# Transposed scores ahead of natural scores in the slots of the first attention layer

**Profiler page.** One profiled execution on the slowest core, in us unless ns is written; L12 is line 12 of the kernel. 1 busy time (PEld: TensorE's weight loads), 2 busy tenths in 40 slices (PEclk: granted clock), 3 DMA queues, 4 the chain that ended last, 5 costly groups with the idle time before them and its releaser, 6 DMA issues. The chain is left out here.

```text
span 1509.9 us, 23242 instructions
## 1 busy us (share of the span) xinstructions
PE 1241.9 (82%) x7077; PEld 709.4 (47%) x7098; DVE 803.3 (53%) x2230; ACT 511.1 (34%) x1019; POOL 338.0 (22%) x533
## 2 busy tenths in 40 slices
PE   5279999999985999999999957898840899999960
PEld 4146666666652444444444423454420456566530
DVE  2267676676635776667666435544650333444352
ACT  2025555555561233223322213333410333333310
POOL 2333333333100000000000023323217700070025
PEclk9989999999996999999999977656965899999985
DMA  7866445444309400000000001111001211131112
GB/s 187 210 197 182 96 105 120 97 107 114 82 3 248 172 1 1 1 0 0 1 0 0 0 22 45 31 27 34 25 2 52 84 42 36 38 85 47 38 60 73
DMA packets 106171, 100.60 MB, mean 67 GB/s; under 512 B 16160, under 2 KB 99104, under 8 KB 103584
## 3 DMA queue, kind: packets, MB, share of 16 engines
q1 hardware_dynamic: 101984, 91.08, 23.5%
q0 software_dynamic: 4096, 8.40, 1.9%
HBM read 50.02 MB, written 41.94 MB: 61 GB/s over the span
## 5 line engine op out<-in xcount | busy, mean ns | idle before, releaser
L842 ACT ACTIVATE region<-bank 128x512 f32<-128x512 f32 x136 | 81.2, 597 | 237.5 <-PE bank L1580 237.4
L808 ACT ACTIVATE region<-bank 128x512 f32<-128x512 f32 x256 | 139.2, 596 | 63.0 <-PE bank L1447 62.5
L1182 DVE TENSOR_TENSOR region<-region,bank 128x512 f32<-128x512 f32 x136 | 93.4, 687 | 112.3 <-PE bank L1583 99.6
L1592 PE MATMUL bank<-region 128*128 128x512 f32 x272 | 140.6, 598 | 6.6 <-DVE region L1190 3.5
L1580 PE MATMUL bank<-region 128*128 128x512 f32 x272 | 140.9, 600 | 1.0 <-ACT region L833 0.8
L635 POOL TENSOR_SCALAR var_e<-mv 128x2 f32<-128x2 f32 (+1 forms) x40 | 9.0, 226 | 585.3 <-DVE mv L978 585.3
L1583 PE MATMUL bank<-region 128*128 128x512 f32 x272 | 139.4, 594 | 0.0
L1348 DVE COPY region<-bank 128x512 f32<-128x512 f32 x80 | 55.4, 692 | 150.7 <-PE bank L1744 150.7
L1023 DVE TENSOR_REDUCE nmax<-bank 128x2 f32<-128x512 f32 x128 | 88.1, 688 | 55.2 <-PE bank L1420 54.6
L1734 PEld LDWEIGHTS bank<-region 128*128 128x128 f32 x640 | 77.4, 191 | 40.1 <-issue 40.1
L1187 DVE TENSOR_TENSOR region<-region,bank 128x512 f32<-128x512 f32 x128 | 88.1, 688 | 13.0
(11 more groups left out here) (249 smaller groups left out, 2375.6 us busy)
## 6 DMA issues: line engine op xcount, KB each, us to landing
region<-own_q_scr SPq DMA_DIRECT2D x16, 768.0 KB, 6.0
region<-kc_scr SPq DMA_DIRECT2D x2, 3072.0 KB, 21.3
own_q_scr<-q_parts SPq DMA_DIRECT2D x32, 192.0 KB, 2.8
region<-own_k_scr SPq DMA_DIRECT2D x32, 192.0 KB, 5.5
region<-q_parts SPq DMA_DIRECT2D x96, 64.0 KB, 2.5
xs_dram<-yu SPq DMA_DIRECT2D x2, 2560.0 KB, 17.2
region<-xs_dram SPq DMA_DIRECT2D x80, 64.0 KB, 1.8
ys_dram<-region SPq DMA_DIRECT2D x80, 64.0 KB, 1.5
```

Source lines behind the costliest of these rows:

```text
L808: act.activation(PR_OWN[u % 4][:, i, :], tr_ps[i][:, :], ACT.Exp, scale=SCALE).then_inc(O.probs[i], 1)
L842: act.activation(hid_s[:, slot, :], gate_ps[slot][:, :], ACT.Silu).then_inc(f.s_ready, 1)
L1182: dve.tensor_tensor(hid_t[:, slot, :], hid_s[:, slot, :], up_ps[slot][:, :], ALU.mult)\
L1592: pe.matmul(y_ps[:, :], w_down, hid_h[:, 1 - slot, :], start=(u == 1), stop=(u == units))\
```

**Timings so far.**

| what | value |
|---|---|
| median of three runs | 1507.63 us (1507.32 to 1511.72) |
| profiled execution, its own time | 1511.71 us |
| profiled execution, span | 1509.9 us |
| PE busy in 250 to 300 us (first attention) | 48.12 us of 50, granted clock 1.00 |
| VectorE busy in the same stretch | 34.76 us |
| ScalarE busy in the same stretch | 28.48 us |
| one exponential of ScalarE (L808), mean | 0.60 us |
| copies of Q (L771, L772), mean | 0.48 and 0.47 us |

**Reference program.**

```python
x = x + _L0_xattn_ref(_layernorm(x, axis=-1), ctx_512, ...)
...
att = jnp.einsum('bhqd,bhkd->bhqk', q, k) * scale
att = jnp.where(causal[None, None], att, -jnp.inf)
y = jnp.einsum('bhqk,bhkd->bhqd', jax.nn.softmax(att, axis=-1), v)
attc = jnp.einsum('bhqd,bhkd->bhqk', qc, kc) * scale
y = y + jnp.einsum('bhqk,bhkd->bhqd', jax.nn.softmax(attc, axis=-1), vc)
return y.transpose(0, 2, 1, 3).reshape(x.shape[0], T, C) @ Wp + bp
```

**Patch.** In each slot TensorE issues the transposed scores first, then the small matmul of place "a", then the natural scores. The order of the other engines stays as it was: ScalarE still empties the "a" use of `misc` before it takes the exponentials of the slot.

```diff
             for s, k in own_slots():
-                if alive(s - 1):
-                    own_scores(s - 1, k)
+                b, u = own_trans(s, k)
+                if alive(b):
+                    own_turned(b, u)
                 e, b = own_shared(s, k, "a")
                 if e:
                     own_misc(e, b)
-                b, u = own_trans(s, k)
-                if alive(b):
-                    own_turned(b, u)
+                if alive(s - 1):
+                    own_scores(s - 1, k)
                 b, u = own_values(s, k)
                 if alive(b) and u % 2 == 1:
                     own_weighted(b, u - 1)
```

**Forecast.** TensorE, busy 48.12 of 50 us, was taken as the limit. New waits less YT's gain were put at about 0.6 us per batch, 8 us over 13 full batches: 1514 us, between 1503 and 1523 in 8 of 10 cases.

**After the run.** The kernel now needs 1.0% more time.

| what | before | after |
|---|---|---|
| median | 1509.68 us (4 runs) | 1526.03 us (1520.90 to 1529.26, 4 runs) |
| ratio of after to before, 95% interval | | 1.0103 (1.0063 to 1.0142) |
| profiled execution, its own time | 1511.71 us | 1520.90 us |
| profiled execution, span | 1509.9 us | 1519.1 us |
| last transposed scores (L1454) start on PE | 447.5 us | 463.0 us |

The kernel became 1.0% slower, about 16 us. In the two traces the loss is made in the first attention: its last transposed scores start 15.5 us later. The execution of after that was profiled is the fastest of its four; behind the attention, in stages that the change leaves alone, it ran 6.3 us shorter than the one of before, so its span is only 9.2 us longer. The place at which the attention ends is therefore the better measure in the traces.

A forecast was written before the change was run, and what follows sets the result against it.

The forecast's parts named there:

- The side: Whole kernel: slower by over 0.3% had chance 0.50, within 0.3% 0.32, faster by over 0.3% 0.18.
- the work itself is unchanged; only what stands between a producer and its consumer moves: Across the reordered stretch: TensorE does the same work, and waits lengthened by the new order lengthen the kernel directly.
- The wait of XT: Slots 5 and 6: Y2 directly follows slot 5's scores, VectorE reads it after the maxima; XT waits 0.8 us, 0.5 more.
- ScalarE's copies of Q ahead of the exponentials: Slot 7: two Q copies and an exponential precede TensorE's refill of the first transposed bank; some 0.3 us new wait.
- The wait of YT: In the batches: YT's wait for Q, 3.1 us in all, should halve.
- The start of the pipeline: Second batch's K loses its 1.78 us wait; transposed scores waiting for the maxima's DMA give about that back.
- 0.5, 0.3 and 0.1 us: Added waits: XT for Y2, slot 7's transposed bank refill behind Q copies and an exponential, and V (may add 0.1).
- The way to a faster kernel: Y2 wait stays because VectorE catches up, YT's wait and the starting wait vanish: about 1502 us; faster had chance 0.18.

**Why the prediction was wrong.**

The kernel took 1526.03 us, 1.0% more than before, where 1514 us was forecast with a range up to 1523. The side was right, but by luck for the greater part: the largest term of the loss was not in the sum.

**The main cause.** Once per batch VectorE splits the row maxima into three bf16 parts, by four small instructions, and GpSimd cuts Q (the queries of another batch) in the same way. In the new order the split runs at the same time as the cut. It takes 3.3 us where it took 1.25. VectorE then adds the attention's output to X late, and TensorE waits 0.74 us per batch for the PSUM bank that this addition empties, before M, the matmul that turns the maxima into rows, can use it. With GpSimd's cut of Q shortened to 4 of 512 columns in every batch but the first, and TensorE's new order kept, the split took 0.95 us from end to end, the wait of M's weight load fell from 1.0 to 0.2 us, a batch took 22.78 us instead of 23.54, and the kernel came to 1511.22 us, ratio 1.0010 (0.9979 to 1.0042). The same shortening in the old order changed nothing (0.9989, 0.9958 to 1.0020). By the start of the last transposed scores, one trace each, the shortening gives 13.9 us in the new order (463.0 to 449.1) and 1.6 us in the old one (447.5 to 445.9): 12.3 of the 15.5 us by which the change made the attention longer hang on the cut. Of the 13.9 us, 11.1 are seen as TensorE's waits: those of M for X, 8.9 us, are gone, and that of the first batch's M for the split fell from 3.0 to 0.8 us. The short cut also lets SyncE write Q, and after it M's row, earlier; that is not where the time came from, since the changed kernel waited only 3.4 us in all for M's DMA.

**The step that failed** is "the work itself is unchanged; only what stands between a producer and its consumer moves". The instructions are the same, but the time of one is not a constant: here it depended on what GpSimd did meanwhile. The prediction took VectorE's times from the rows of the old order and moved them, so the sum had no term for the longer split, and none for M. It looked for waits between engines that exchange data, and Q's cut and the split of the maxima exchange none. The sign stood in the trace of before: L1040 took 0.49 us there and its twin L1036, same shape, 0.20; L1040 ended at 269.94, just after a GpSimd instruction that ended at 269.89.

M was open to a late VectorE for the reason that the prediction gave for XT: in the new order it follows the use of the bank before it without a pair's natural scores in between. With the short cut M's weight load still waited 0.2 us for X in fourteen batches, and in the old order only in the last; that took M's spare time, and the longer split went beyond it.

The Trainium skill states this as a rule, in "SBUF — State Buffer", section "Who interferes with whom": a VectorE copy or cast in a two-port mode contends with GpSimd, and a VectorE instruction with two SBUF inputs with a GpSimd instruction that reads SBUF; the one that comes second fully blocks until the first is done, while a reduction does not contend. The traces agree in each point that they can show: the two casts (0.20 us alone, 1.03 and 1.19 under GpSimd) and the two-input subtractions (0.23 alone, 0.67 and 0.33) each began after a GpSimd instruction and ended 0.05 to 0.08 us after it, and a reduction, which reads PSUM, kept its 0.69 us. In the trace of before a subtraction that began 0.09 us ahead of GpSimd's cast kept its 0.23 us. No row shows the mode in which a cast ran.

**The wait of XT, the transposition of the next batch's input, for VectorE to read Y2, the cross-attention's sums, out of the bank they share: right in kind, somewhat smaller.** Half a microsecond more per batch was forecast, from 0.3 to 0.8. TensorE's idle time before XT grew from 0.3 to 0.6 us, that of its weight load from 0.5 to 0.9. In a pair of kernels that both kept GpSimd off the split, putting the two slots of Y2 and XT back to the old order took XT's wait back to 0.3 us and 5.2 us off the attention. This is the second cause, and it remains in the kernel with the short cut, whose period is 22.78 us, against 22.33 with the same short cut in the old order. XT's idle time is 0.3 of these 0.45 us; the rest is not assigned.

**ScalarE's copies of Q ahead of the exponentials: in the forecast place, but no cost of the forecast size is shown.** Some 0.3 us per batch were forecast. The first weight load of the transposed scores (L1444) does wait 3.4 us in twelve batches for the exponentials, 0.3 us each. TensorE itself idled there 1.5 us in three places, from 20 to 480 us, against 0.8 in two before. The second weight load (L1451) shows 12.9 us of waits in 53 places, but the kernel with the short cut has the same (13.7 us in 57) at a ratio of 1.0010: a weight load that waits is not yet a TensorE that does.

**The wait of YT, the transposition of the attention's result, for ScalarE's copy of Q: wrong.** It should have halved, and was 3.1 us before and 3.2 after. The wait of K, the matmul of the keys, for the copy of YT, 2.8 us before, went away instead, which was not forecast.

**The start of the pipeline: right on what vanishes, wrong on what is given back.** The 1.78 us wait for the second batch's keys is gone; TensorE's waits for that DMA fell from 21.4 us in two to 18.2 in one. It was to be given back in waits for M's DMA, but these fell from 5.5 to 3.4 us. It went instead to a wait of 3.0 us that the first batch's M has for the split, which GpSimd's cut held up there too (3.35 us, where it took 0.95 before):

```profile
PE bank L1502 <- DVE nmax_p L1042: 3.0, 1, 3.0
```

**The sum.** Its terms as they stand, 0.5, 0.3 and 0.1 us less half of YT's 3.1 us over twelve batches, come to 0.77 us per batch and not to 0.6, and 8 us above 1507.63 would be 1515.6 us and not 1514. With the short cut the new order costs 0.45 us per batch, 3.2 us of the attention in all (445.9 to 449.1); the rest of the changed kernel's 1.05 us per batch comes with the longer split.

**The way to a faster kernel**, about 1502 us, in which XT's wait for Y2 stays as it is and YT's vanishes, did not come about: the first nearly doubled (3.8 to 7.3 us) and the second stayed.

**What to carry to other kernels.**

When a change moves one engine's work in time, list what every other pair of engines will then do at the same moment, also pairs that share no data; on this kernel a split of 1.25 us on VectorE became 3.3 us under GpSimd's cut. In the profile, an instruction of one shape with two durations (0.20 and 0.49 us here) is the sign: see whether the longer one ends with an instruction of another engine. To find out whether an overlap is the cause, shorten the other engine's work and run the same shortening in the old order as a control. Moving the work instead can make a new wait, as it did here: with GpSimd's cut delayed until after the split the kernel took 1559.83 us.

**What the runs showed of the hardware that was not expected.**

Small VectorE instructions on SBUF (128 x 64) took up to six times their own time beside GpSimd: 1.19 us for a cast of 0.20. GpSimd paid little: its subtraction of Q took 1.16 us with the cut delayed until after the split, the same in the changed kernel, where it ran against the split, and 1.24 us in the batch of before in which the split's last instruction started with it.

Delaying GpSimd's cut of Q until after the split cost nothing measurable in the old order (ratio 1.0007, 0.9974 to 1.0041), but took the new one from a ratio of 1.0103 to 1.0335: SyncE issues its DMAs in program order, so six writes of Q, 3.86 us of issue, stood before the one row of M that TensorE then waited for, 32.7 us in fourteen batches. TensorE's clock fell as well: from 110 to 480 us the granted clock was 0.96 in this kernel, against 1.00 in the changed one from 110 to 460 us, and behind a wait of 2.45 us for M's row it was 0.52 for 3.5 us.
